# Octet 1 transposed once, with its shifted slabs by two on-chip DMAs

### What is the reference?

```python
def ref(x, w3, b3, w5, b5, w7, b7, w_pw, b_pw, w_a1, b_a1, w_a2, b_a2):
    x3, x5, x7 = dwconv(x, w3, b3, 1), dwconv(x, w5, b5, 2), dwconv(x, w7, b7, 3)
    x_out = einsum('bchw,oc->bohw', concatenate([x3, x5, x7], axis=1), w_pw) + b_pw
    g = mean(x_out, axis=(2, 3))
    weights = softmax(mish(g @ w_a1.T + b_a1) @ w_a2.T + b_a2, axis=1)
    return einsum('bk,bkchw->bchw', weights, stack([x3, x5, x7], axis=1))

out = x + ref(group_norm(x, groups=32, eps=1e-5), ...)
```

### What does the change do?

Octet 1 is handled as octets 2 and 3 were: three groups of transposes, then two DMAs for the shifted slab. These are issued from ScalarE's queue, right after its last placement. ScalarE's order and TensorE's hooks move with it. Unit 7 (channels 24 to 27) is added to x in SBUF and stored, in place of being added by DMA; the fills shrink to channels 4 to 23, the order of the last stores and weighings changes, and the first half of unit 0 is weighed ahead of unit 7.

```diff
-WEIGH_ORDER = (1, 2, 3, 4, 5, 6, 7, 8, 0)
+WEIGH_ORDER = (1, 2, 3, 4, 5, 6, 7, 0, 8)
-DMA_ADDED = ((1, 2), (3,), (4,), (5,), (6,), (7,))
-STORED_ORDER = (8, 9, 0)
-X_KEPT_AT = {0: 0, 8: 4, 9: 6}
+DMA_ADDED = ((1, 2), (3,), (4,), (5,), (6,))
+STORED_ORDER = (0, 7, 9, 8)
+X_KEPT_AT = {0: 0, 7: 4, 8: 8, 9: 10}
+KEPT = 12
-FILLED = (slice(4, 16), slice(16, 28))
+FILLED = (slice(4, 14), slice(14, 24))
-DOUBLED = 2
+DOUBLED = 1
-        x_kept = stage[:, 1, 0, :].rearrange("p (c x) -> p c x", x=P)
+        x_kept = stage[:, 1, 0:2, :].rearrange("p j x -> p (j x)").rearrange("p (c x) -> p c x", x=P)
+        def shift_slabs(engine, octet):
+            chans = slice(octet * OCTET, (octet + 1) * OCTET)
+            for side in range(2):
+                engine.wait_ge(placed[side], items_until(turn_item(octet, len(windows_of(octet)) - 1), side))
+            engine.dma_start(xT[0:P // 2, chans, 1, :], xT[P // 2:P, chans, 0, :]).then_inc(shifted[octet], 16)
+            engine.dma_start(xT[P // 2:P, chans, 1, 0:(WINDOWS - 1) * BC],
+                             xT[0:P // 2, chans, 0, BC:WINDOWS * BC]).then_inc(shifted[octet], 16)
...
             place(1, 0)
+            place(1, 2)
+            shift_slabs(nc.scalar, 1)
+            evict(3)
             row_sums(1, 3)
-            evict(3)
-            place(1, 2)
             row_means(1)
             row_squares(1, 1)
             evict(4)
-            place(1, 4)
             evict(5)
             row_squares(1, 2)
             evict(6)
             corners(1)
+            evict(7)
+            place(2, 0)
             row_squares(1, 3)
             row_variances(1)
-            evict(7)
-            place(2, 0)
             evict(8)
+            place(2, 1)
             row_sums(3, 0)
             row_means(3)
-            place(2, 1)
...
             for u in WEIGH_ORDER:
-                weigh(u)
+                if u == 7:
+                    weigh(0, 0, 2)
+                weigh(u, 2 if u == 0 else 0)
...
+            add_threes(0)
+            add_threes(7)
             add_threes(8)
-            add_threes(0)
...
             place(1, 1)
             row_stats(2, 0)
-            place(1, 3)
...
-                if at == (3, 1):
+                if at == (3, 0):
                     turn(1, 0)
-                if at == (3, 3):
+                if at == (3, 0):
                     turn(1, 1)
-                if at == (4, 1):
+                if at == (3, 2):
                     turn(1, 2)
-                if at == (5, 0):
-                    turn(1, 3)
-                if at == (5, 3):
-                    turn(1, 4)
-                if at == (7, 2):
+                if at == (7, 3):
                     turn(2, 0)
```

More of the change, by code:

```diff
@@ L65 @@
 UNIT_OF = {c: u for u, (first, n) in enumerate(UNITS) for c in range(first, first + n)}
-WEIGH_ORDER = (1, 2, 3, 4, 5, 6, 7, 8, 0)
-FROM_X = (0, 8)
+WEIGH_ORDER = (1, 2, 3, 4, 5, 6, 7, 0, 8)
 WHOLE = 9
-DMA_ADDED = ((1, 2), (3,), (4,), (5,), (6,), (7,))
-STORED_ORDER = (8, 9, 0)
-X_KEPT_AT = {0: 0, 8: 4, 9: 6}
+DMA_ADDED = ((1, 2), (3,), (4,), (5,), (6,))
+STORED_ORDER = (0, 7, 9, 8)
+X_KEPT_AT = {0: 0, 7: 4, 8: 8, 9: 10}
+KEPT = 12
 LATE_BANKS = 8
 KEPT_FROM = 4
-FILLED = (slice(4, 16), slice(16, 28))
+FILLED = (slice(4, 14), slice(14, 24))
 EDGES = (H - 3, H - 2, H - 1, None, 0, 1, 2)
@@ L435, in shift @@
             def shift(octet):
[L437 to L442, removed]
+                shift_slabs(sp, octet)
             def load_x(q, js=range(NJ)):
@@ L473, in _ @@
             sp.dma_start(x_kept[:, 0:KEPT_FROM, :], t["x_tiles"][:, 0:KEPT_FROM, :]).then_inc(x_kept_in, 16)
-            sp.dma_start(x_kept[:, KEPT_FROM:, :], t["x_tiles"][:, OC - KEPT_FROM:OC, :]).then_inc(x_kept_in, 16)
+            sp.dma_start(x_kept[:, KEPT_FROM:KEPT, :], t["x_tiles"][:, OC - KEPT + KEPT_FROM:OC, :]).then_inc(x_kept_in, 16)
             fill_out(0)
@@ L541, in evict, with weigh @@
                 nc.scalar.copy(y_place(c, 1), ps[:, conv_bank(c), 0:N0]).then_inc(evicted, 1)
-            def weigh(u):
+            def weigh(u, done=0, stop=None):
                 first, n = UNITS[u]
@@ L550, in weigh @@
                     act.wait_ge(conv_done, first + n)
-                for c in range(first, first + n):
+                for c in range(first, first + n)[done:stop]:
                     y3 = y_at(c, 1, 0)[:, 0, :] if first < EVICTED else in_psum(c, 1, 0)[:, 0, :]
@@ L555, in weigh @@
                                                 scale=wt[:, 0:1])
-                last.then_inc(weighed, 1)
+                if stop is None:
+                    last.then_inc(weighed, 1)
             def row_means(q):
@@ L1192, in between @@
                     turn(2, 2)
-                if at == (10, 1):
+                if at == (11, 1):
                     group_means(2)
-                if at == (11, 0):
+                if at == (12, 0):
                     group_vars(2)
@@ L1198, in between @@
                     turn(3, 0)
-                if at == (12, 3):
+                if at == (12, 2):
                     turn(3, 1)
-                if at == (13, 2):
+                if at == (14, 0):
                     turn(3, 2)
-                if at == (12, 3):
+                if at == (13, 0):
                     hidden_weights()
-                if at == (13, 0):
+                if at == (13, 3):
                     group_means(3)
-                if at == (14, 0):
+                if at == (14, 3):
                     group_vars(3)
-                if at == (14, 3):
+                if at == (15, 2):
                     gather_means(0)
-                if at == (16, 1):
+                if at == (16, 2):
                     gather_means(1)
-                if at == (16, 2):
+                if at == (17, 0):
                     gather_means(2)
-                if at == (16, 3):
+                if at == (17, 0):
                     gather_means(3)
-                if at == (17, 1):
+                if at == (17, 2):
                     hidden()
-                if at == (18, 3):
+                if at == (19, 0):
                     logits()
```

### Where does the old version spend its time?

How to read it: one execution, slowest core, us unless ns; L and a number is a source line. 1 busy time by engine, 2 the same in 40 slices (tenths; PEclk the granted TensorE clock), 3 DMA queues, 4 the chain that set the end, 5 groups by cost and what they waited for, 6 DMA issues and landing times.

```text
span 71.8 us, 1333 instructions; the slowest of 8 cores (70.0 to 71.8 us)
## 1 busy us (share of the span) xinstructions
PE 59.2 (82%) x418; PEld 56.5 (79%) x418; DVE 50.1 (70%) x114; ACT 43.0 (60%) x112; POOL 36.9 (51%) x65
## 2 busy tenths in 40 slices
PE   4999699139996999999998999999999999990000
PEld 4999499039994999999996988789999999980000
DVE  2962278494288579998899999334899998978000
ACT  3990536900891999999999440031699996590000
POOL 6900110399740999999899853000000798359100
PEclk9999999975899999999999999999999999999995
DMA  0799999999999899999859799989992389997992
GB/s 5 240 220 235 260 302 343 304 346 333 320 330 319 291 348 372 340 305 336 291 156 219 147 256 176 194 215 146 214 322 98 17 112 111 147 156 135 156 258 78
DMA packets 7766, 16.42 MB, mean 229 GB/s; under 512 B 848, under 2 KB 3408, under 8 KB 7760
## 3 DMA queue, kind: packets, MB, share of 16 engines
q1 hardware_dynamic: 6752, 14.71, 71.6%
q0 software_dynamic: 864, 1.57, 17.2%
q10 hardware_dynamic: 144, 0.07, 0.5%
HBM read 13.13 MB, written 3.67 MB: 234 GB/s over the span
## 4 chain that ended last, share of the span: by engine, by line
PE 53%; DMA 13%; DVE 12%; POOL 3%; SPq 3%; issue 3%; ACT 2%; POOLq 2%; DVEq 0%; ACTq 0%
PE ps L1264 43%; DMA bands<-bands_dram 13%; DVE bn L824 5%; PE ps L1139 5%; SPq L432 3%; DVE bands L941 3%; DVE stage L1043 2%; ACT stage L553 2%; POOLq L182 2%; POOL stage L807 1%; POOL scale L655 1%; DVE xn L866 1%; PE ps L1093 1%; PE ps L1106 1%; PE ps L1085 1%
## 5 line engine op out<-in xcount | busy, mean ns | idle before, releaser
L1264 PE MATMUL ps<-bands,xT 128*128 128x192 f32 (+1 forms) x256 | 42.4, 314 | 2.6 <-DMA bands<-bands_dram 2.6
L1264 PEld LDWEIGHTS ps<-bands,xT 128*128 128x128 f32 x256 | 38.0, 195 | 3.1 <-DVE xT L417 2.8
L824 DVE BATCH_NORM_STATS2 bn<-stage 128x6 f32<-128x512 f32 x24 | 15.4, 682 | 1.9 <-DMA stage<-x_rows_dram 1.9
L799 POOL DMA_DIRECT2D out_dram<-stage x6 | 5.4, 900 | 14.7 <-DVE stage L1043 14.1
L1139 PE MATMUL ps<-pack_b_sb,xn 128*128 128x128 f32 x54 | 7.9, 273 | 0.7 <-DVE xn L866 0.7
L541 ACT COPY y_own<-ps 128x384 f32<-128x384 f32 x12 | 5.6, 472 | 4.6 <-PE ps L1264 4.6
L655 POOL TENSOR_TENSOR scale<-var_eps,minus_half 128x1 f32<-128x1 f32 (+3 forms) x4 | 4.1, 1024 | 6.9 <-DVE var_eps L855 6.9
L417 ACT COPY xT<-ps 128x512 f32<-128x512 f32 (+2 forms) x12 | 5.9, 496 | 2.5 <-PE ps L1139 2.4
L1139 PEld LDWEIGHTS ps<-pack_b_sb,xn 128*128 128x128 f32 x54 | 6.3, 140 | 1.0 <-DVE xn L866 1.0
L1273 PE MATMUL ps<-ones_sb 128*128 128x128 f32 x36 | 6.1, 349 | 1.0 <-POOL ones_sb L645 1.0
L1273 PEld LDWEIGHTS ps<-ones_sb 128*128 128x128 f32 x36 | 5.9, 262 | 1.0 <-POOL ones_sb L645 1.0
(11 more groups left out here) (96 smaller groups left out, 72.4 us busy)
## 6 DMA issues: line engine op xcount, KB each, us to landing
stage<-x_rows_dram SPq DMA_DIRECT2D x12, 512.0 KB, 14.7
out_dram<-x_tiles_dram SPq DMA_DIRECT2D x2, 768.0 KB, 10.5
bands<-bands_dram SPq DMA_DIRECT2D x8, 140.0 KB, 10.2
stage<-x_rows_dram SPq DMA_DIRECT2D x4, 256.0 KB, 11.0
stage<-x_rows_dram SPq DMA_DIRECT2D x1, 1024.0 KB, 10.8
out_dram<-stage POOLq DMA_DIRECT2D x4, 256.0 KB, 5.6
bands<-bands_dram SPq DMA_DIRECT2D x8, 110.0 KB, 10.9
xT<-xT SPq DMA_DIRECT2D x2, 288.0 KB, 7.0
```

The costliest lines, as they stand in the source:

```text
L799: nc.gpsimd.dma_start(t["out"][:, first:first + n, :], mix[:, first:first + n, :], accum_op=ALU.add).then_inc(accumulated, 16)
L824: last = nc.vector.bn_stats(bn6[:, q, j, half, :], x_slot(q)[:, j, half * 512:half * 512 + 512])
L1264: ins = nc.tensor.matmul(pairs[:, :, places, :], xT[:, c, parity, m * BC:m * BC + P], rhs, start=(n == 0), stop=(n == 3))
```

### How long did it take before?

| | before |
|---|---|
| median of 3 runs | 74.57 us (73.62 to 77.8) |
| the profiled execution | 73.55 us, slowest core's span 71.8 us |
| spans of the 8 cores | 70.0 to 71.8 us |
| mean granted TensorE clock | 0.948 to 0.986 |
| TensorE, products / weight loads | 59.2 us (82%) / 56.5 us (79%) |
| VectorE / ScalarE / GpSimd | 50.1 / 43.0 / 36.9 us (70 / 60 / 51%) |
| chain that ended last | TensorE 53%, DMA 13%, VectorE 12% |

### What was expected?

TensorE was taken to bound the kernel; a gain of 1.0 us was taken back by a wait of 1.6, and 0.7 - 0.4 = +0.3 us on 73.6 to 74.6 us gave 74.1 us, range 72.7 to 75.6.

### Did it help?

Run time went up by 16.9%.

The kernel became slower: 87.03 us median of 4 runs (86.0 to 87.56) against 74.97 us of 4 runs (73.62 to 77.8). Some executions of any kernel fall into a slower state, with a lower clock on the cores of one die, and ratios and means are taken over the others; the ratio is 1.1695, 95% interval 1.1611 to 1.1779. The profiled execution took 87.21 us, the span of its slowest core 85.4 us (71.8 before). All eight cores show it, 83.0 to 85.4 us.

A forecast was written before the change was run, and what follows sets the result against it.

The forecast's parts named there:

- Nine transposes fewer save 1.0 us: TensorE's chain of waits: octet 1 needs 9 transposes in place of 18, so about 1.0 us leaves the chain.
- The slabs are ready to be copied near 24.5 us: Octet 1: transposes done by about 24.0, last copy near 24.5, ScalarE issues the two copies at about 24.5 and 25.2.
- The copies land in 5.5 us, since ScalarE's queue holds nothing else: Octet 1's copies between partitions: 5.5 us taken, between 4.3 us under few loads and 10.8 us behind bands and fills.
- Were the copies landed early, channel 8 would begin near 30.7, with ScalarE's evictions close behind: Channel 8 begins near 30.7, 0.7 us later than before; evictions of channels 3 and 4 near 29.8, inside the wait.
- The tail gains 0.4 us, from a last pass of GpSimd and a last store of two channels in place of four: Kernel's end: last GpSimd pass and last store cover two channels in place of four, 0.4 us gained.
- The strongest way to be slower: Copies share the engines badly and land in 10.8 us; channel 8 begins at 36.0, kernel about 79 us.

### Why was the prediction wrong?

The prediction was 74.1 us, 72.7 to 75.6, and no change; measured were 87.03 us and a ratio of 1.17. **The main cause: channel 8 waited 11.0 us for the two copies within SBUF that now make octet 1's shifted slab, since they took 11.9 and 14.7 us to land, under 3.5 MB of loads that SyncE's queue still had to move.** With those loads held back the same copies landed in 3.6 and 4.1 us, and channel 8 did not wait for them on the slowest core and 1.2 us at most on the others; with octet 1 transposed twice again the kernel took 72.3 us against 73.1.

The backlog could be read from the profile of the kernel before, in the row of a load that SyncE issues at 21.5 us, 3 us ahead of the copies (size, us to landing):

```profile
pack_g_sb<-pack_g_dram SPq DMA_DIRECT2D x1, 257.5 KB, 14.9
```

- *Nine transposes fewer save 1.0 us.* This step held: 45 records of them in place of 54, and from the first transpose of octet 1 to channel 8's turn TensorE took 6.75 us in place of 7.45, with two records of products more in between (about 0.3 us). It was buried in the wait. TensorE was not without a gap there, though: it waited for the normalised rows, 0.7 us before and 1.0 after. With this and the later start of the core, channel 8 was asked for at 30.17 us and not at 29.1.
- *The slabs are ready to be copied near 24.5 us.* The issue was at 25.36, on a core whose first convolution began 0.5 us later. This step held within 0.4 us.
- *The copies land in 5.5 us, since ScalarE's queue holds nothing else.* **This is the step that failed.** It took an empty queue for a free path. The 16 DMA engines are common to both queues. From 32 to 34 us they served the queues packet for packet, 209 to 204, and a packet of the copies was about a quarter of one of the loads. With rows of 4.6 KB in place of 576 bytes in the copies they landed in 8.9 and 10.2 us, and the kernel took 80.6 us. The landing of 10.8 us, seen for such a copy late in the kernel before, was taken for an unlikely case. The 14.9 us of `pack_g` were the better price: so long was what had been issued ahead of the copies still under way. Nor would SyncE's own queue have helped: from there the same copies took 12.9 and 14.4 us, and the kernel 87.1 us. The Trainium skill, "DMA: Bandwidth & Descriptors", section "Issuing engines are not separate DMA queues", says that DMAs of all issuing engines run on the same 16 DMA engines and interleave; the trace agrees, with 11.9 and 14.7 us. The Trainium skill, on the same page in the section "Queues, rings and completion order", says that an engine takes turns between queues a packet at a time; the trace agrees from 32 to 36 us, with 209 to 204 and 252 to 253 packets.
- *Were the copies landed early, channel 8 would begin near 30.7, with ScalarE's evictions close behind.* With the loads held back it began at 30.54 us, behind an eviction of ScalarE by 0.4 us. The mechanism was right; that the two numbers agree to 0.2 us is in part luck, as the issue came 0.9 us later than forecast and the landing then took 4.1 us and not 5.5.
- *The clock* stood in no term. It fell to 0.50 inside the wait and was 0.51 over the 5.9 us behind it on the slowest core, which cost 2.9 us by estimate. With forty idle products put into the wait it stayed at 1.00 from 41 to 47 us on five of the eight cores; three of them, which kept it beyond 70 us, took 35.1 us from channel 8 to the last product, and the slowest core without the idle products took 37.8. The kernel took 84.4 to 85.4 us.
- *The tail gains 0.4 us, from a last pass of GpSimd and a last store of two channels in place of four.* Measured 0.9 us between last product and end, and 0.8 us in the time with only that part of the change in place. The way was half right: the last store is issued 2.2 us behind the last product in both kernels, so the shorter pass gave nothing there; the store itself landed in 3.9 us with 128 KB in place of 4.6 us with 256 KB.
- *The strongest way to be slower* named this mechanism, with a landing of 10.8 us and 79 us in all. It came out worse: 14.7 us to land, 3.9 more, and the clock.

### What carries over to other kernels?

Price a DMA by what all queues hold at the moment of its issue, not by its own queue: read the us to landing of what was issued last before that time. A small copy that the critical engine needs soon does not belong into a stretch that loads fill. If it must be there, long rows help: rows of 4.6 KB in place of 576 bytes gave 80.6 us in place of 87 here, in one run, since the two queues took turns by packets whatever their size. And a wait that lasts costs twice where it lets TensorE's clock fall.

### What did the runs show of the hardware?

- Two hardware queues with work took turns by packets: 209 to 204 and 252 to 253 in windows of 2 us, with packets of 576 against some 2,300 bytes; 67 to 70 with both near 3.6 KB.
- With the DMA engines full, the first packet of a copy came about 4 us after its issue on an empty queue (issued 25.4, first seen after 29; issued 24.7, first seen after 28); with the engines idle it came within 1.6 us (issued 25.4, first seen from 26 to 27). Why it is so long was not tried, and stays open.
- Copies of 576 and 512 byte rows within SBUF moved 245 GB/s in the best microsecond when alone, while the loads moved 330 to 350.
- Behind 11 us without work TensorE ran at 1.2 GHz on the slowest core, clock 0.51, for another 5.9 us of full work; on the seven others, which had waited 10.5 to 11.6 us, the clock was 0.58 to 0.81 from 41 to 47 us. After a wait of 6.3 us, on the slowest core of the kernel with rows of 4.6 KB in the copies, it was 0.55 over the 5.3 us behind it.
- Idle products did not always keep the clock: where they ended 2.3 to 3.0 us before the work, three cores of four fell to 0.72 to 0.76 over the 6 us behind, and the fourth, with 3.0 us, stayed at 1.00. Where they ended 0.8 to 1.8 us before it, all four cores stayed at 1.00.
